# Cross-attention on one core: maxima spread by broadcast weights, scores first in the last pair, every unit subtracted on VectorE

### What does this kernel compute?

```python
context = concat([context, prompt @ w_prompt, xn @ w_img])      # 4416 keys
q, k, v = split(xn @ w_q), split(context @ w_k), split(context @ w_v)   # 8 heads of 64
sim  = einsum('bhid,bhjd->bhij', q, k) * 64**-0.5
attn = softmax(sim, axis=-1)
x = x + einsum('bhij,bhjd->bhid', attn, v) @ w_out + b_out
```

### Which lines change?

`DIRECT` is emptied, so that VectorE subtracts in every unit. The diagonal products and their buffer go; VectorE writes the four maxima of a query row to `m4` (rounded for TensorE), and TensorE takes each column, broadcast to 128 x 128, as the weights against an identity. In the last pair, from its second chunk on, both units' scores are issued before the attention of the chunk before, and the denominators of the third pair behind them. Three chunks in place of five are summed on TensorE in the last pair; GpSimd adds up the others. ScalarE waits for GpSimd's last sum before it writes the masks of the self-attention.

```diff
-PE_QUADS = (1, 3, 5, 7, 8)
+PE_QUADS = (2, 5, 8)
-DIRECT = {p * NU + 2 * g for p in (0, 2) for g in (1, 3, 5, 7)}
+DIRECT = set()
...
-        onesr = at("onesr", [P, P], F32R)
+        eyer = at("eyer", [P, P], F32R)
-        diag = at("diag", [P, 512], F32R)
-        m4 = at("m4", [P, 2, 4], F32)
+        m4 = at("m4", [P, 2, 4], F32R)
...
             act.wait_ge(pv_done, PAIRS * JT)
+            act.wait_ge(summed, len(SUMMED))
...
             def look_max(p, c, k):
+                if p and c == NCH - 1:
+                    dve.wait_ge(top_ready, p)
...
             def pair_max(p):
                 dve.wait_ge(pr_max, 4 * NCH * (p + 1))
-                link(dve.tensor_reduce(m4[:, p % 2, :], mx[:, :, :], AX_X, ALU.max))
-                if p:
-                    dve.wait_ge(mb_done, p)
-                for i in range(4):
-                    k = 2 * (i % 2) + i // 2
-                    dve.tensor_scalar(diag[:, i * P:(i + 1) * P], ident[:, :], m4[:, p % 2, k:k + 1], None,
-                                      ALU.mult).then_inc(dg_ready, 1)
+                dve.tensor_reduce(m4[:, p % 2, :], mx[:, :, :], AX_X, ALU.max).then_inc(top_ready, 1)
...
             def spread_max(p):
                 ps = bank_free("spread", p)
-                pe.wait_ge(dg_ready, 4 * (p + 1))
-                mm(ps[:, :], onesr[:, :], diag[:, :], start=True, stop=True).then_inc(mb_done, 1)
+                pe.wait_ge(top_ready, p + 1)
+                for i in range(4):
+                    k = 2 * (i % 2) + i // 2
+                    ins = mm(ps[:, i * P:(i + 1) * P], m4[:, p % 2, k:k + 1].broadcast_to([P, P]), eyer[:, :], start=True, stop=True)
+                ins.then_inc(mb_done, 1)
...
-                    if p and g == 2:
+                    if ahead and p and g == 2:
                         spread_den(p - 1)
-                    if u:
+                    if u and (ahead or g == 0):
                         attend_chunk(*before(p, g))
                     if ahead:
                         looks(p + 1, next_chunk(g), 1)
                     scores(u + 1)
+                    if g == 2 and not ahead:
+                        spread_den(p - 1)
+                    if g and not ahead:
+                        attend_chunk(*before(p, g))
```

More of the change, by code:

```diff
@@ L314, in perceiver @@
         pr_done, pr_max = sem("pr_done"), sem("pr_max")
-        dg_ready, mb_done, mb_ready = sem("dg_ready"), sem("mb_done"), sem("mb_ready")
+        top_ready, mb_done, mb_ready = sem("top_ready"), sem("mb_done"), sem("mb_ready")
         st_done, mid_ready, e_ready, pv_done = sem("st_done"), sem("mid_ready"), sem("e_ready"), sem("pv_done")
@@ L393, in perceiver @@
                 takes_scores(p * NU + 2 * g + 1)
+                if not ahead and g == 2:
+                    takes(("den", p - 1), den_kept, p)
         quads_free = last_use[6]
@@ L897, in up_projections @@
                         dve.tensor_copy(dst[:, :, :, k], src[:, :, :, 1 - k]).then_inc(bd_ready, 1)
-                dve.tensor_copy(onesr[:, :], ones[:, :]).then_inc(gsel_ready, 1)
+                dve.tensor_copy(eyer[:, :], ident[:, :]).then_inc(gsel_ready, 1)
                 dve.tensor_scalar(negr[:, :], ones[:, :], -1.0 / XD, None, ALU.mult).then_inc(gsel_ready, 1)
@@ L1151, in keep_busy @@
                 for i in range(n):
-                    mm(o[:, 0:P], onesr[:, :], negr[:, :], start=True, stop=True)
+                    mm(o[:, 0:P], eyer[:, :], negr[:, :], start=True, stop=True)
             def transposed(n, xn):
@@ L1330, in attend_chunk @@
                         ins = mm(DEN[32 * g:32 * g + 32, :], ones[0:r, 0:32], ering[(p * NU + t // 2) % RING][0:r, :, t % 2, :],
-                                 start=(c == PE_QUADS[0]), stop=(t + 4 >= JT))
+                                 start=(c == PE_QUADS[0]), stop=(t == max(i for q in PE_QUADS for i in tiles_of(q) if i % 4 == g)))
                     ins.then_inc(quad_done, 1)
```

### Where does the old version spend its time?

One profiled execution on the slowest core, in us unless ns is written; L12 is line 12 of the kernel. 1 busy time (PEld: TensorE's weight loads), 2 busy tenths in 40 slices (PEclk: granted clock), 3 DMA queues, 4 the chain that ended last, 5 costly groups with the idle time before them and its releaser, 6 DMA issues.

```text
span 457.6 us, 9067 instructions
## 1 busy us (share of the span) xinstructions
PE 431.8 (94%) x3552; PEld 348.2 (76%) x3552; DVE 340.0 (74%) x635; ACT 251.5 (55%) x511; POOL 163.0 (36%) x101
## 2 busy tenths in 40 slices
PE   3999989999799999999996889899999999999997
PEld 2787766666477878776663556388999999999997
DVE  4588648888667678868996466355867889998883
ACT  4575374444254545444443464527957795776651
POOL 2455006888265565447885455410000000000000
PEclk9999999999699999999998999999999999999999
DMA  8990000000000000010000000499000554660000
GB/s 230 250 286 3 0 1 1 1 1 1 2 1 0 1 2 1 0 47 2 1 1 0 1 1 1 147 308 363 5 1 1 196 196 147 222 217 5 1 1 24
DMA packets 18922, 30.64 MB, mean 67 GB/s; under 512 B 2432, under 2 KB 14208, under 8 KB 18880
## 3 DMA queue, kind: packets, MB, share of 16 engines
q1 hardware_dynamic: 18752, 29.79, 21.0%
q0 software_dynamic: 128, 0.26, 0.2%
HBM read 29.79 MB, written 0.26 MB: 66 GB/s over the span
## 4 chain that ended last, share of the span: by engine, by line
PE 86%; ACT 5%; DVE 5%; POOL 3%; issue 1%; DMA 1%; DVEq 0%; POOLq 0%; ACTq 0%
PE bank L1317 13%; PE bank L1214 10%; PE bank L1302 10%; PE bank L1203 8%; PE bank L1513 5%; PE bank L1518 5%; PE bank L1514 5%; PE bank L1224 4%; PE bank L1536 3%; PE bank L1535 3%; ACT ering L683 3%; PE bank L1538 2%; PE bank L1421 2%; POOL esum L555 2%; PE bank L1390 2%; DVE ering L929 1%
## 5 line engine op out<-in xcount | busy, mean ns | idle before, releaser
L929 DVE TENSOR_TENSOR ering<-bank,mb 128x512 f32<-128x512 f32 (+1 forms) x128 | 79.3, 666 | 33.4 <-PE bank L1302 31.2
L877 DVE TENSOR_REDUCE mx<-bank 128x1 f32<-128x512 f32 (+1 forms) x144 | 87.6, 659 | 21.5 <-PE bank L1224 21.3
L683 ACT ACTIVATE ering<-ering 128x512 f32<-128x512 f32 (+1 forms) x128 | 74.4, 614 | 35.3 <-DVE ering L929 35.2
L555 POOL TENSOR_TENSOR esum<-esum,ering 128x1024 f32<-128x1024 f32 (+1 forms) x32 | 74.4, 2324 | 15.3 <-ACT ering L683 12.8
L1317 PE MATMUL bank<-ering,v 128*64 128x256 f32 (+1 forms) x560 | 73.0, 398 | 4.7 <-ACT ering L683 2.8
L1302 PE MATMUL bank<-qh,ks 64*128 64x256 f32 (+1 forms) x560 | 65.6, 293 | 0.7 <-DVE ering L929 0.7
L555 POOL TENSOR_TENSOR esum_odd<-esum_odd,ering 128x1024 f32<-128x1024 f32 (+1 forms) x22 | 51.4, 2338 | 38.0 <-ACT ering L683 37.7
L635 ACT ACTIVATE ks<-bank 128x512 fp32r<-128x512 f32 (+1 forms) x36 | 20.9, 580 | 76.4 <-PE bank L1214 76.4
L1317 PEld LDWEIGHTS bank<-ering,v 128*64 128x64 f32 (+1 forms) x560 | 37.4, 139 | 31.9 <-ACT ering L683 10.5
L1302 PEld LDWEIGHTS bank<-qh,ks 64*128 64x128 f32 (+1 forms) x560 | 48.9, 188 | 12.0 <-issue 9.9
L1513 PE MATMUL bank<-xh,gu_l 128*128 128x256 f32 x180 | 47.2, 284 | 0.0
(11 more groups left out here) (213 smaller groups left out, 956.2 us busy)
## 6 DMA issues: line engine op xcount, KB each, us to landing
wgu<-exp_wgu SPq DMA_DIRECT2D x8, 1408.0 KB, 6.3
wd<-exp_wd SPq DMA_DIRECT2D x8, 640.0 KB, 7.5
wdt_s<-wdT SPq DMA_DIRECT2D x3, 1024.0 KB, 11.5
raw<-ctxT SPq DMA_DIRECT2D x3, 512.0 KB, 9.1
wgu<-base_wgu SPq DMA_DIRECT2D x1, 1408.0 KB, 6.2
raw<-ctxT SPq DMA_DIRECT2D x5, 256.0 KB, 8.4
wd<-exp_wd SPq DMA_DIRECT2D x16, 64.0 KB, 7.4
wd<-base_wd SPq DMA_DIRECT2D x1, 640.0 KB, 7.5
```

The source lines that it names most:

```text
L555: pool.tensor_tensor(acc_e, acc_e, ering[n % RING][0:r, :, part, :], ALU.add).then_inc(summed, 1)
L683: act.activation(e, e, ACT.Exp, scale=XD ** -0.5).then_inc(e_ready, 1)
L877: dve.tensor_reduce(mx[:, k, c:c + 1], bank_at["look", p, c, k][:, 0:keys_of(c)], AX_X, ALU.max).then_inc(pr_max, 1)
L929: dve.tensor_tensor(ering[u % RING][0:r, h, 0:n, :], bank_at["scores", u, h][0:r, 0:n * T].rearrange("p (n t) -> p n t", n=n), top_of, ALU ...
```

### What were the times without the change?

| | |
|---|---|
| median of 3 runs | 461.23 us (459.44 to 462.95) |
| profiled execution | 459.42 us, span 457.6 us |
| granted TensorE clock, mean | 0.985 of full speed |
| busy: TensorE, VectorE, ScalarE, GpSimd | 431.8, 340.0, 251.5, 163.0 us |
| shares in the chain that ended last | PE 86%, ACT 5%, DVE 5%, POOL 3% |
| maxima spread for pairs 0, 1, 2, 3 at | 60.9, 117.9, 191.2, 246.9 us |

### Did it help?

Run time went down by 3.1%.

The changed kernel takes 446.56 us (445.98 to 447.64) beside 460.68 us (459.44 to 462.95) for the kernel before: a ratio of 0.9691, 95% interval 0.9647 to 0.9735. That is 14.1 us less; the forecast was 455.8 us, 5 us less, with a range down to 450.5 us.

What follows compares the result with a forecast made beforehand. VectorE was to limit the first and third pair, TensorE the second, a loop in series the last before the change. -8 + 2 + 1 = -5 us, and some tenths for the clock, gave 455.8 us, range 450.5 to 461.0.

Steps and rivals of the forecast that it cites:

- +2, 0, +1 and -8 us: Forecast changes by pair: first 2 us longer, second unchanged, third 1 us longer, last 8 us shorter.
- the end of a pair as a wait alone: Pair boundary: without diagonal products, about 2.5 us of TensorE's 3.6 us wait goes; small maximum, narrow matmuls and copy remain.
- "some tenths" for the clock: Whole kernel: some tenths of a us gained from a higher clock behind shorter idle times.
- forecast to stay: Second pair: bound by TensorE, so its time stays unchanged.
- VectorE as the limit of the first pair: First pair: 5.6 us of added subtractions against 2 to 3 us idle make VectorE the limit; 2 us longer.
- The third pair: forecast 1 us longer: Third pair: VectorE gets eight more subtractions, 5.6 us, but has more slack than in the first; 1 us longer, boundary included.
- The last pair: forecast -8 us: Last pair: shorter chunks give 4.4 us, two column sums fewer 2.0, the drain of the end about 1.5.

### Why was the prediction wrong?

The direction was right; the gain was 14.1 us and not 5. The main cause of the measured outcome is two gains of like size. Putting back VectorE's diagonal products alone costs the changed kernel 8.8 us (446.56 to 455.37 us); putting back the old order and the five column sums of the last pair alone costs 6.9 us (453.50 us). The subtractions moved to VectorE take 2.3 us of that away (444.25 us with them back on TensorE). Together 13.4 of the 14.1 us. By pairs the forecast was +2, 0, +1 and -8 us; measured were -3.2, -2.9, +1.0 and -8.5. So the miss lies in the first two pairs, in two steps.

**The step that failed: the end of a pair as a wait alone, with "some tenths" for the clock.** The prediction took 2.5 us off TensorE's wait of 3.6 us at the end of a pair and gave the clock almost nothing. The wait did shrink by that much: from 3.6 to 1.0 us at the end of the third pair, from 2.6 to 0.2 at the end of the first. But TensorE, idle from about 115 to 118 us, was granted half its clock (1.2 GHz in place of 2.4) from about 118 to 127 us, in the second pair, which was forecast to stay and became 2.9 us shorter. The clock's part is shown by itself: with 30 small matmuls to fill that idle time, 30 more at the end of the third pair, and nothing else changed, the kernel before fell from 462.43 to 456.35 us, and the changed kernel with the diagonal products put back from 455.37 to 451.33 us. So about 4 of the 8.8 us are clock. The profile of before had it: the row of the clock by slices shows a 6 at that place, and stretches of 4 us show 0.67, 0.50, 0.55. The page "TensorE: Matmul & The Clock Gate" of the Trainium skill (section "What's actually happening") has the throttled clock as the default that activity releases, with these two levels. The traces agree: in the kernel before, each stretch of 1 us from 118 to 127 us shows 0.50, and ahead of 117 and behind 128 us 1.00.

**The second step that failed: VectorE as the limit of the first pair, forecast 2 us longer, measured 3.2 us shorter.** The prediction set 5.6 us of new subtractions on VectorE against 2 to 3 us of idle time, and nothing for the matmuls that TensorE was spared. The runs show TensorE as the limit. With the diagonal products put back this pair took 56.2 us, 2.4 more; with its eight subtractions back on TensorE it took 54.6 us, 0.8 more, although VectorE then had eight subtractions, 5.0 us, less to do. The two add up to the 3.2 us. VectorE does fill up, as forecast: it no longer waits for anything once it has begun. But the chain inside the pair is made of matmuls alone, and a chunk in which TensorE subtracts took 5.74 us where one without takes 5.56. VectorE's room had been taken too small as well: the trace had 4.1 us of its waiting for rough scores, and the products' 2.6 us at the pair's end left its queue, 6.7 us for 5.0 us of subtractions (22.4 us in place of 17.4). The prediction's own figures had most of this: 48.76 busy of 58 us leave 9.2 idle, of which some 3 lie ahead of the first subtraction; and 5.6 less 2 to 3, less 2.5 for the wait, is 0.1 to 1.1 us longer and not 2.

**The third pair: forecast 1 us longer, measured 1.0 us longer, for another reason; the number was met by luck.** The loss was not the subtractions on VectorE, but one multiplication with both inputs in SBUF that came while GpSimd was adding: 2.45 us in place of 0.43. TensorE ran out of work for 2.1 us, and the granted clock was 0.66 in the 4 us behind it. Moved into the last pair, where VectorE has room, that multiplication gave 3.4 us (443.11 us), with the third pair at 53.3 us, all subtractions still on VectorE. The Trainium skill's page "SBUF — State Buffer", section "Who interferes with whom", says that a VectorE instruction with two SBUF inputs and a GpSimd instruction that reads SBUF exclude each other for the whole instruction. The traces agree: VectorE's 2.45 us end 0.28 us behind GpSimd's addition.

**The last pair: forecast -8 us, measured -8.5.** The mechanism held: subtraction and exponential left the chain, a chunk costs 3.5 us (forecast 3.6; 4.1 before, and 1.0 more with a column sum), and no matmul of the pair waited for GpSimd. The order and the two column sums together are 7.0 us of it (40.4 us, 47.4 with both put back), 1 us less than forecast; the other 1.5 us is the start of the pair. With the old order but TensorE filled ahead of the spreading this pair took 47.3 us in place of 48.9, so that part is the clock, for which nothing had been set down here. That the sum came so close is in part luck.

### What carries over to other kernels?

The gaps of 2 to 4 us in TensorE's work had two prices here: their own length, and some 3 to 10 us at half the clock behind them, which at the end of a pair fall into the next one; read the granted clock in short stretches behind each gap before you call a stage unchanged. An engine that never waits need not be the limit: look whether the others wait for it. When an engine gets more work, subtract from it both what it waited for and what leaves its queue, in the same stretch. And where one VectorE instruction takes many times its usual length, look at what GpSimd was doing then: moving that instruction can be worth more than the work that seemed to fill the engine.

### What did the runs show of the hardware?

- How much clock an execution loses varies. The kernel before ran between 459.5 and 463.2 us beside these runs, with a mean granted clock of 0.985 in its shortest and 0.977 or 0.978 in those above 462 us. With the idle time filled it stayed between 455.97 and 456.68 us, at 0.999 to 1.00.
- In the third pair of the changed kernel TensorE's wait was 2.1 us, and the clock of 4 us behind it (232 to 236 us) was 0.66. At the end of the first pair of the kernel before, TensorE went idle at 115.3 us; the clock shows 1.00 from 116 to 117 us, 0.67 in the next 1 us and 0.50 behind it.
- VectorE's SBUF products of 128 x 128 took 274 ns at the least and up to 1,369 ns beside GpSimd's additions, and its 128 x 256 multiplication 0.43 to 2.45 us. Its subtractions, whose one input is in PSUM, took 664 ns on average after the change and 666 before, beside the same additions.
- A column of maxima broadcast to 128 x 128 as TensorE's weights loaded in 185 to 190 ns, like other 128 x 128 weights; the four narrow matmuls took 0.6 us in the chain.
